# A graph layer's attention stage on one Trainium2 core: seven of 25 edge tiles from a two-part float32r table, with another owner for the one-hots

## The edit

Seven tiles of a block are found by TensorE instead of five, and POOL gathers 18 instead of 20. The table is split into two float32r parts instead of three bf16 parts, so a tile takes 14 matmuls instead of 21, and a block 98 instead of 105. The one-hots leave ScalarE: VectorE makes them by one comparison for each of the seven slots, in two chunks of four and three tiles, placed between its picks; they are float32r and single-buffered. Seven tiles go round five PSUM banks. POOL's wait for TensorE at the head of a block is gone. SBUF is laid out anew, with tiles of layer 0 and of the attention stage at the same addresses.

```diff
+F32R = mybir.dt.float32r
...
-PT = 5
+PT = 7
+PA = GT * MUL * 3 * MUL
 GT1 = BT - PT
 PC = PT * P
 BC = BJ * TW
-SPLITS = 3
+CHUNKS = ((0, (PT + 1) // 2), ((PT + 1) // 2, PT))
+SPLITS = 2
+BANKS = 5
 ROUND = 12582912.0
-assert NBATCH * BJ == NJ and BC <= 512 and PT <= 5
+assert NBATCH * BJ == NJ and BC <= 512 and BC % 2 == 0 and BANKS <= PT <= 2 * BANKS
...
-        split_lo = big[:, 3 * T:3 * T + NJ * TW // 2].bitcast(BF16)
...
+            lows = sb2("lows", [P, NJ * TW], F32R)
+            highs = sb2("highs", [P, NJ * TW], F32R)
+            hot_f = sb2("hot", [P, NBATCH * PC], F32R)
+            qb = [sb2(f"qb{i}", [P, PC]) for i in range(2)]
...
+        def split(s, g):
+            return (highs, lows)[s][:, g * BC:(g + 1) * BC]
+
+        def hot(c):
+            first_tile, end_tile = CHUNKS[c]
+            return hot_f[:, NBATCH * P * first_tile:NBATCH * P * end_tile].rearrange("p (g e) -> p g e", g=NBATCH)
...
             def next_block(b, pair, k):
-                sp.wait_ge(near_ready, b * NBATCH + NBATCH)
-                sp.dma_start(qb[k], qrows[bass.ds(b + 2, 1), :].to_broadcast([P, PC])).then_inc(qb_in[k], 16)
+                sp.wait_ge(hot_ready[1], b + 1)
+                sp.dma_start(qb[k][:, :], qrows[bass.ds(b + 2, 1), :].to_broadcast([P, PC])).then_inc(qb_in[k], 16)
...
             def gather_block(b, pair, k):
                 pool.wait_ge(ring_used, b + 1)
-                pool.wait_ge(found_ready, b * PT + 2 * PT)
                 pool.wait_ge(idx1_in[k], pair * 16 + 16)
                 pool.nop(nofuse=True)
                 for t in range(GT1):
...
-            def find_rows(b, k):
-
-                pe.wait_ge(hot_ready, b * NBATCH + NBATCH + 2)
-                for i in range(PT):
-                    pe.wait_ge(found_used, b * PT + i + 1)
-                    for g in range(NBATCH):
-                        for s in range(SPLITS):
-                            mm = pe.matmul(found[i][:, 0:BC], hot[k][:, g, i * P:(i + 1) * P], split(s, g),
-                                           start=g == 0 and s == 0, stop=g == NBATCH - 1 and s == SPLITS - 1)
-                    mm.then_inc(found_ready, 1)
+            def find_rows(b):
+
+                for c, (first_tile, end_tile) in enumerate(CHUNKS):
+                    pe.wait_ge(hot_ready[c], b + 1)
+                    for i in range(first_tile, end_tile):
+                        before = BANKS if i >= BANKS else PT if i >= PT - BANKS else PT - BANKS
+                        pe.wait_ge(found_used, b * PT + i + 1 - before + PT)
+                        at = (i - first_tile) * P
+                        for g in range(NBATCH):
+                            for s in range(SPLITS):
+                                mm = pe.matmul(found[i % BANKS][:, 0:BC], hot(c)[:, g, at:at + P], split(s, g),
+                                               start=g == 0 and s == 0, stop=g == NBATCH - 1 and s == SPLITS - 1)
+                        mm.then_inc(found_ready, 1)
 
             pe.wait_ge(splits_ready, NBATCH)
-            find_rows(0, 0)
             turn(hid[0:1, 1, 0:P], filled[:, T - 1:T], P)
-            find_rows(0, 0)
             turn(hid[0:1, 1, 0:P], filled[:, T - 1:T], P)
             turn(hid[:, 1, 0:1], cr[2][0:1, :], 1)
-            with pe.Fori(0, PAIRS) as pair:
-                for k in (1, 0):
-                    find_rows(pair * 2 + 2 - k, k)
+            with pe.Fori(0, BLOCKS) as b:
+                find_rows(b)
...
-            def one_hot(b, pair, k):
-
-                act.wait_ge(qb_in[k], pair * 16 + 16)
-                act.wait_ge(found_ready, b * PT + PT)
-
-                def nearness(g):
-                    n = b * NBATCH + g
-                    act.wait_ge(hot_ready, n + (2 if g == 0 else 1))
-                    act.activation(near[g % 2], qb[k], ACT.Square, bias=near_bias[:, g:g + 1])\
-                       .then_inc(near_ready, 1)
-
-                nearness(0)
-                for g in range(NBATCH):
-                    if g + 1 < NBATCH:
-                        nearness(g + 1)
-                    act.wait_ge(near_ready, b * NBATCH + g + 1)
-                    act.activation(hot[k][:, g, :], near[g % 2], ACT.Relu, scale=-2.0, bias=one)\
-                       .then_inc(hot_ready, 1)
-
-            one_hot(0, 0, 0)
             with act.Fori(0, PAIRS) as pair:
                 for k in range(2):
-                    one_hot(pair * 2 + k + 1, pair + k, 1 - k)
                     exponents(pair * 2 + k, k)
                     rows_out(pair * 2 + k, k)
             exponents(BLOCKS - 1, 0)
...
                 dve.sem_inc(sums_stored[m], 16)
...
-                hi, mid, lo = (split(s, b).rearrange("p (w j) -> p w j", j=BJ) for s in range(SPLITS))
-                rest = picked[0]
+                hi, lo = (split(s, b).rearrange("p (w j) -> p w j", j=BJ) for s in range(SPLITS))
                 link(dve.tensor_copy(hi, whole))
-                link(dve.tensor_tensor(rest, whole, hi, ALU.subtract))
-                link(dve.tensor_copy(mid, rest))
-                dve.tensor_tensor(lo, rest, mid, ALU.subtract).then_inc(splits_ready, 1)
+                dve.tensor_tensor(lo, whole, hi, ALU.subtract).then_inc(splits_ready, 1)
 
...
-            def pick(b, k):
+            def one_hot(b, n, k, c):
+
+                first_tile, end_tile = CHUNKS[c]
+                if c == 0:
+                    dve.wait_ge(qb_in[k], n * 16 + 16)
+                dve.wait_ge(found_ready, b * PT + end_tile)
+                for g in range(NBATCH):
+                    ins = dve.tensor_scalar(hot(c)[:, g, :], qb[k][:, first_tile * P:end_tile * P],
+                                            slot_of[:, g:g + 1], None, ALU.is_equal)
+                ins.then_inc(hot_ready[c], 1)
+
+            def pick(b, n, k):
 
                 edges = bass.ds(b * PT, PT)
                 dve.tensor_tensor(mask[:, k, :, :], amod[:, edges].unsqueeze(2).to_broadcast([P, PT, BJ]),
...
                 dve.wait_ge(mask_ready, b + 1)
 
                 def keep_one(i):
-                    dve.wait_ge(found_ready, b * PT + 2 * PT + i + 1)
+                    dve.wait_ge(found_ready, b * PT + PT + i + 1)
                     if i > 1:
                         dve.wait_ge(picked_ready, b * PT + i - 1)
-                    dve.tensor_tensor(picked[i % 2], found[i][:, 0:BC].rearrange("p (w a) -> p w a", a=BJ),
+                    dve.tensor_tensor(picked[i % 2], found[i % BANKS][:, 0:BC].rearrange("p (w a) -> p w a", a=BJ),
                                       mask[:, k, i:i + 1, :].to_broadcast([P, TW, BJ]), ALU.mult).then_inc(found_used, 1)
 
                 keep_one(0)
...
                         keep_one(i + 1)
                     dve.wait_ge(found_used, b * PT + PT + i + 1)
                     dve.tensor_reduce(ring[:, k, GT1 + i, :], picked[i % 2], AX, ALU.add).then_inc(picked_ready, 1)
+                    if i + 1 == CHUNKS[0][1]:
+                        one_hot(b + 1, n + k, 1 - k, 0)
+                one_hot(b + 1, n + k, 1 - k, 1)
 
             def softmax_block(b, pair, k):
                 n = b * BLOCK_STEPS
...
                                                  ALU.mult, ALU.add)
                 ins.then_inc(scanned1, 1)
 
...
+            for c in range(2):
+                one_hot(0, 0, 0, c)
             with dve.Fori(0, PAIRS) as pair:
                 for k in range(2):
-                    pick(pair * 2 + k, k)
+                    pick(pair * 2 + k, pair, k)
                     softmax_block(pair * 2 + k, pair, k)
-            pick(BLOCKS - 1, 0)
+            pick(BLOCKS - 1, PAIRS, 0)
             softmax_block(BLOCKS - 1, PAIRS, 0)
```

More of the change, by code:

```diff
@@ L60 @@
 ABSENT = 1 << 20
+rows_end = 2 * SLOTS * HC + SLOTS * GT * XW
 SHC = 4 * CT
+LATE = (TPAD * 4 - 2 * BLOCKS * PT - 3 * PC) // SHC
 BLOCK_STEPS = 6
@@ L101, in build @@
         attns = sb("attns", [P, 2 * D])
-        bases = sb("bases", [P, 1 + BJ + NBATCH + 1])
+        bases = sb("bases", [P, 1 + BJ + NBATCH])
         iota = bases[:, 1:1 + BJ]
-        near_bias = bases[:, 1 + BJ:1 + BJ + NBATCH]
-        one = bases[:, 1 + BJ + NBATCH:]
+        slot_of = bases[:, 1 + BJ:1 + BJ + NBATCH]
         ident = sb("ident", [P, P])
@@ L113, in build @@
         filled = big[:, 2 * T:3 * T]
-        split_lo = big[:, 3 * T:3 * T + NJ * TW // 2].bitcast(BF16)
         dstf = sb("dstf", [P, T])
         keep = sb("keep", [P, T])
[L117 to L144, removed]
+        msgs_f = sb("msgs", [P, 120 * D])
+        sums_f = sb("sums", [P, 120 * D])
         prod_f = sb("prod", [P, 2 * 2 * PA])
@@ L147, in build @@
         prod_b = [prod_f[:, (2 * i + 1) * PA:(2 * i + 2) * PA] for i in range(2)]
[L148 to L152, removed]
+        idx = sb("idx", [P, SLOTS, GT], I32)
         def msgs(m, tiles):
@@ L158, in build @@
         state = sb("state", [P, D])
-        v_f = sb("v_f", [P, max(3 * BJ * D, 2 * PC)])
+        v_f = sb("v_f", [P, 3 * BJ * D])
```

(57 more changed lines are left out.)

## The computation

```python
# layer 0: h = layernorm(x + self(x) + segment_sum(messages(x[src], edge_attr), dst))
# layer 1:
s_src = h @ attn_w[:d]
s_dst = h @ attn_w[d:]
e = s_src[src] + s_dst[dst]
e = jnp.where(e >= 0, e, LEAKY_SLOPE * e)
m = jax.ops.segment_max(e, dst, num_segments=N)
ex = jnp.exp(e - m[dst])
denom = jax.ops.segment_sum(ex, dst, num_segments=N)
alpha = ex / denom[dst]
out = jax.ops.segment_sum(h[src] * alpha[:, None], dst, num_segments=N)
out = layernorm(h + out)
```

## Baseline

| what | before |
|---|---|
| time, median of 3 (lowest to highest) | 7700.68 us (7698.39 to 7708.93) |
| span of the profiled execution | 10226.3 us |
| busy in that span: PE / DVE / ACT / POOL | 6469.2 / 5013.5 / 3261.4 / 5757.4 us |
| gathers by POOL in layer 0 / in the attention stage | 3126 / 2500 |
| mean granted TensorE clock (1 is full speed) | 0.737 |

### One profiled run, no edit

The page is one execution under the profiler, slowest core; times in us unless marked ns, Lnnn a source line. Parts: engine busy times, 40 slices in busy tenths (PEclk is TensorE's granted clock), DMA queues, the critical chain, the costliest instruction groups (busy, mean ns, idle before and its releaser), DMA issues.

```text
span 10226.3 us, 80982 instructions
## 1 busy us (share of the span) xinstructions
PE 6469.2 (63%) x21671; PEld 3367.5 (33%) x21671; DVE 5013.5 (49%) x8628; ACT 3261.4 (32%) x4929; POOL 5757.4 (56%) x6031
## 2 busy tenths in 40 slices
PE   5666666666666666666516666666666666666662
PEld 3333333433333333434312222222222222222221
DVE  6676666667666666777633222222222222222222
ACT  2323232323323232222203333333333333333330
POOL 6666666666666666666565445555445554445555
PEclk7777777777777777777657777777777777777775
DMA  2111111111111111111101111111111111111111
GB/s 51 37 34 37 35 37 35 37 37 35 37 35 37 35 37 33 29 31 31 40 14 35 29 28 30 31 30 30 30 27 30 31 30 30 29 28 30 30 30 23
DMA packets 338423, 331.33 MB, mean 32 GB/s; under 512 B 184277, under 2 KB 279541, under 8 KB 337859
## 3 DMA queue, kind: packets, MB, share of 16 engines
q0 software_dynamic: 196032, 148.74, 11.5%
q1 hardware_dynamic: 142370, 182.39, 5.7%
HBM read 219.80 MB, written 110.86 MB: 32 GB/s over the span
## 4 chain that ended last, share of the span: by engine, by line
PE 37%; issue 29%; another core or an unknown queue 18%; ACT 7%; DVE 6%; DMA 1%; SPq 1%; ACTq 0%; POOL 0%; DVEq 0%; POOLq 0%
PE tpw L545 25%; PE hid L545 6%; ACT early L570 2%; PE hid L490 2%; ACT hid L564 2%; PE hid L494 2%; PE tpw L501 2%; DVE msgs L882 1%; DVE prod L817 1%; DVE red L829 1%; DVE early L829 1%; ACT hv L577 1%; ACT junk_row L593 1%; ACT early L581 1%
## 5 line engine op out<-in xcount | busy, mean ns | idle before, releaser
L402 POOL DMA_INDIRECT early<-in_x_wide,idx x3126 | 2991.1, 957 | 1919.2 <-DVE prod L817 988.5
L402 POOL DMA_INDIRECT prod<-table,idx x2500 | 2374.1, 950 | 2305.4 <-PE hid L545 1568.4
L545 PE MATMUL tpw<-xs,early 128*128 128x462 bf16 x7000 | 2221.3, 393 | 1048.5 <-issue 1038.5
L501 PE MATMUL tpw<-w3s,early 128*128 128x256 f32 x6252 | 2039.0, 492 | 54.5 <-DVE prod L817 53.8
L501 PEld LDWEIGHTS tpw<-w3s,early 128*128 128x128 f32 x6252 | 1521.3, 252 | 761.9 <-issue 353.9
L545 PE MATMUL tpw<-big,early 128*128 128x462 bf16 x3500 | 1383.6, 395 | 586.6 <-issue 585.9
L494 PE MATMUL hid<-hid,w2s 128*128 128x384 f32 x1044 | 633.2, 699 | 1742.4 <-ACT hid L564 1108.6
L1079 DVE TENSOR_TENSOR prod<-tpw,mask 128x462 f32<-128x462 f32 x500 | 319.8, 640 | 2729.9 <-remote 2185.4
L570 ACT ACTIVATE early<-hid,b2s 64x384 f32<-64x384 f32 x1044 | 602.3, 577 | 2905.0 <-remote 1857.9
L545 PEld LDWEIGHTS tpw<-xs,early 128*128 128x128 bf16 x7000 | 702.3, 101 | 2031.0 <-issue 1454.4
L808 DVE TENSOR_TENSOR prod<-tpw,early 128x1152 f32<-128x1152 f32 x521 | 704.7, 1353 | 886.0 <-remote 813.7
(11 more groups left out here) (176 smaller groups left out, 5718.0 us busy)
## 6 DMA issues: line engine op xcount, KB each, us to landing
scan<-prod SPq DMA_DIRECT2D x125, 425.0 KB
early<-in_x_wide,idx POOLq DMA_INDIRECT x3126
scan<-sums SPq DMA_DIRECT2D x130, 384.0 KB
early<-qrows SPq DMA_DIRECT2D x126, 320.0 KB
prod<-table,idx POOLq DMA_INDIRECT x2500
early<-in_radial_t SPq DMA_DIRECT2D x262, 48.0 KB
big<-in_sh SPq DMA_DIRECT2D x131, 48.0 KB
idx<-in_src SPq DMA_DIRECT2D x262, 6.0 KB
```

The lines of the kernel that those rows point to most:

```text
L402: return pool.indirect_dma_start(out=dest, out_offset=None, in_=source, in_offset=bass.IndirectOffsetOnAxis(ap=index, axis=0))
L501: mm = pe.matmul(tpw_v(b)[:, t, :], hid2[:, b, at:at + P], w3s[:, :], start=True, stop=True)
L545: mm = pe.matmul(found[i][:, 0:BC], hot[k][:, g, i * P:(i + 1) * P], split(s, g), start=g == 0 and s == 0, stop=g == NBATCH - 1 and s == S ...
```

## A guess before measuring

The prediction took GpSimd's gathers, 1.25 us apart, to bound the attention block; two fewer save 2.5 us in each of 125 blocks, so 7700 - 312 = 7388, called 7390 us, with a range of 7270 to 7590.

## Measured

Run time went down by 2.8%.

| what | before | after |
|---|---|---|
| time, median (lowest to highest) | 7700.23 us (7698.39 to 7708.93) | 7484.92 us (7484.81 to 7485.94) |
| ratio to before, with 95% interval | 1 | 0.972 (0.9707 to 0.9733) |
| span of the profiled execution | 10226.3 us | 7483.0 us |
| mean granted TensorE clock in the profile | 0.737 | 0.837 |

The change saves 215 us, or 1.72 us in each of the 125 blocks. The profiled execution of the kernel before took 10226.3 us where the timed ones took 7700, and that of the kernel after 7483.0 where they took 7485, so the two spans can't be subtracted.

The account below looks back on a forecast made before the run.

Parts of the forecast that it names:

- POOL bounds the block: Attention block before: 20 gathers 1.25 us apart need 25.0 us, above TensorE's 20.6 us for 105 matmuls.
- Two gathers fewer are the gain: Attention block: 18 gathers need 22.5 us, 2.5 us less, or 312 us over 125 blocks.
- TensorE stays under POOL: Attention block after: 98 float32r matmuls take 19.2 us if each costs what a bf16 one does.
- The strongest way to a slower kernel: Float32r matmuls at 0.30 us make TensorE set the block at 29.4 us, kernel about 8250 us; slower had chance 0.13.
- VectorE's new work costs nothing: Attention block: picks add 2.5 us, comparisons about 5.7; VectorE at 18 to 20 us stays under 22.5, nothing in the sum.
- some tens of us of new waits: Allowance for VectorE's little slack in the attention block, put in the range and not in the sum.

## Afterwards

### Why the prediction was right, and what its sum left out

The main cause of the outcome: a block of the attention stage (25 tiles of edges, 125 blocks in all) is set by the gathers of GpSimd (POOL), one for a tile, which start 1.25 us apart, and two of 20 were taken away. TensorE finds the two tiles instead, and VectorE now makes by comparisons the one-hots (matrices of zeros and ones that select the rows). The forecast was 7390 us with a range of 7270 to 7590; the kernel took 7484.92 us, which is faster as forecast and 95 us short of the forecast gain.

**POOL bounds the block (right).** The forecast took 20 x 1.25 us = 25.0 us a block as the limit, although the profile of the kernel before showed POOL idle for 11.40 us at a block's head until TensorE was done. It laid this wait to the profiled execution, because 5626 gathers at 1.25 us already came to 7030 us of the timed 7701. Two runs bear that out. With the wait alone removed from the kernel before, the time was 7710.12 us against 7710.09 (ratio 0.9999, 0.999 to 1.0009), and gathers started 1.251 us apart without a break. With one more gather and 21 matmuls fewer a block, the kernel before took 7864.72 us: 1.24 us a block more. Why that one profiled execution took 10226 us was not found.

**Two gathers fewer are the gain (right).** The forecast had 2.5 us a block, 312 us in all. With the changed kernel put back to 20 gathers and all else kept, the time was 7733.67 us, 0.3% slower than before. With 18 gathers and no comparisons on VectorE after the first block it was 7390.37 us, 303 us under the kernel before in the same job (7693.4). So the term was sized within 9 us, and the float32r table, the lower number of matmuls and the dropped wait bring no time by themselves: they make room for the two extra tiles.

**TensorE stays under POOL (right in effect, off in size).** The forecast assumed that a float32r matmul of 462 columns costs what a bf16 one does, 0.196 us. It costs 0.211 us, so 98 take 20.7 us instead of 19.2, still below POOL's block. The strongest way to a slower kernel, float32r at 0.30 us, did not come.

**VectorE's new work costs nothing (the step that failed).** The forecast put VectorE at 18 to 20 us a block, and it was 18.0 us (776.62 us busy in 1000, times 23.16 us). There was room, as foreseen. But the forecast looked only at VectorE's own time and gave the comparisons nothing in the sum; its range alone allowed for some tens of us of new waits. They act on POOL: a gather beside them takes 0.97 to 1.28 us instead of 0.94, and the block 23.16 us instead of 22.5. That is 0.66 x 125 = 83 us, the greater part of the missing 95. The rest can't be told from the difference between jobs, in which the kernel before took 7693 to 7710 us. With the comparisons in a slower form of the same instruction, one that also writes a sum, gathers were back at a mean of 0.944 us and the kernel took 7397.38 us, 296 us under the kernel before in the same job, although VectorE was then 95% busy. In tensor-tensor form, with two operands read from SBUF, a part of the loss stayed: 7463.07 us, 247 us under the kernel before in its job, with single gathers of up to 1.35 us.

The runs show that the form of VectorE's instruction decides, and that reading and writing the same tiles is not enough; the lower rate of the slower form was not tested by itself, and the runs don't show the inside of it. They do show how a stretched gather ends. In the kernel after, the 86 gathers of 1000 us that ran beside comparisons of 512 columns took between 0.97 and 1.28 us, and each ended 0.12 to 0.13 us after the end of one comparison; beside comparisons in the slower form the ends fell anywhere.

The Trainium skill, page "SBUF — State Buffer", section "Who interferes with whom", gives a reason: VectorE and GpSimd share one of VectorE's two pairs of ports to SBUF, a tensor-scalar instruction can run in a mode that takes both pairs, the form that writes out its accumulator doesn't, and a tensor-tensor instruction with two SBUF inputs takes the shared read port. The three forms measured here, 987, 948 and 973 ns for a gather over the whole span, agree with that. The same section of the Trainium skill says that the second to issue is blocked fully, for the whole of the other's instruction. The fixed distance of the ends agrees with a wait for the end of an instruction. But a comparison takes 0.48 us and no gather grew by more than 0.34, with seven comparisons in a row beside it: the price here is a part of one comparison for a gather, 0.66 us for a block, and not the whole row.

### What to carry to other kernels

Where GpSimd's gathers bound a stage, count them at the distance of their starts (here 1.25 us), and price what is moved to VectorE by what it does to GpSimd too, not only by whether VectorE has room: here a slower form of the comparison made the kernel about 1% faster than the fast form (7397 against 7485 us in two jobs, with ratios to the kernel before of 0.9615 and 0.972). And where the profiled execution is much longer than the timed ones, test a wait that it shows against the count of work in the timed run before building on it: the 11.40 us wait at each block's head was worth nothing.

### What the runs showed of the hardware

- Instructions of VectorE stretch GpSimd's indirect gathers by their form: tensor-scalar comparisons (0.48 us for 512 columns), up to 1.28 us for a gather of 0.94; tensor-tensor with two SBUF operands, up to 1.35 us; tensor-scalar with a written sum (0.74 us for 512 columns), and mask multiplies with one operand in PSUM, nothing (0.944 us in the mean for both).
- A gather that the fast tensor-scalar comparisons stretch ends at a fixed time after the end of one of them: 0.12 to 0.13 us with 512 columns, 0.15 to 0.16 with 384, in 172 gathers of the kernel after. With 384 and 256 columns and five found tiles, half of the stretched gathers do (41 of 82, at 0.16 us), and the others end 0.29 to 0.49 us after one.
- The stretch is not in proportion to the comparisons: with 384 and 256 columns instead of 512 and 384 it was 0.2 us a block instead of 0.66.
- A float32r matmul of 462 columns at full clock (0.98 granted over 1000 us of the stage) comes every 0.211 us; its weight load of 128x128 shows 191 ns, against 101 to 103 ns for bf16, and runs beside the matmuls.
